# Attention results kept as features by tokens, split norms read from PSUM, and new instruction orders in a two-layer attention kernel

## The edit

The value products of the cross-attentions are laid out so that a product with a block of ones gives, in PSUM, the sum of the exponentials under each feature; VectorE takes its reciprocal and multiplies, and the result is the operand of the projection. Here the products contract over all 128 rows (two heads stacked) instead of 64. In self-attention VectorE spreads the row of sums over 32 partitions with a shuffle, takes the reciprocal and multiplies with a mask; the projection of a tile is four products (before two), of which three (`out3a`) can run ahead of the last quarter. The stages `out1` and `out2` and ScalarE's copies `pv` and `val` are gone. High part and whole of a split norm are both computed from PSUM, by either engine. The orders of all engines are new (among others, the context's keys and values of `xb` now come behind the self-attention), and so are the numbers from which the fixed filler counts are worked out.

```diff
-BY_ACT = ["lt:b1", "out2:xa"]
+BY_ACT = ["out2:xa"]
+
+HIGH_BY = {"a3": (ACT_, DVE_), "b1": (ACT_, ACT_), "b3": (ACT_, DVE_)}
+WHOLE_BY = {"a3": (ACT_, DVE_), "b1": (ACT_, ACT_), "b3": (ACT_, DVE_)}
...
-NEG_BY_ACT = (0,)
+NEG_BY_ACT = ()
...
+    ones_v = new("ones_v", [128, VW])
+    parity = new("parity", [128, 2])
...
-                nc.gpsimd.memset(vc[i][:], 1.0).then_inc(S("vc_set"), 1)
+                nc.gpsimd.memset(vc[i][:], 0.0).then_inc(S("vc_set"), 1)
+            nc.gpsimd.memset(ones_v[:], 0.0).then_inc(S("ones_zero"), 1)
+            pool.wait_ge(S("ones_zero"), 1)
+            for r in range(2):
+                nc.gpsimd.memset(ones_v[NK * r:NK * r + NK, HD * r:HD * r + HD], 1.0).then_inc(S("ones_set"), 1)
+            pool.wait_ge(S("ones_set"), 2)
...
-                        h = 4 * qd + j
-                        mm = nc.tensor.matmul(bank(pv)[VW * j:VW * j + VW, 0:Q], vx[:, kt, h * VS:h * VS + VW],
+                        a = (4 * qd + j) * VS - HD * (qd % 2)
+                        mm = nc.tensor.matmul(bank(pv)[VW * j:VW * j + VW, 0:Q], vx[:, kt, a:a + VW],
                                               probs[:, (KT * qd + kt) % NP, j % 2 * 2 + j // 2, :], start=(kt == 0), stop=last,
                                               tile_position=(0, VW * j))
...
+                    pe.wait_ge(S(f"v_even_{inst}"), 1)
                     for i in range(2 if inst == "xa" else 1):
                         drained(pe, (f"exp:{inst}:{m}:{i}:{c}" if inst == "xa" else f"exp:{inst}:{m}:{c}", b))
                     c_, n = columns(inst, c)
+                    pe.wait_ge(S("ones_set"), 2)
                     for j in range(4):
-                        for hl in range(2):
-                            h, r = 8 * m + 2 * j + hl, NK * hl
-                            mm = nc.tensor.matmul(o[VW * j:VW * j + VW, hl, 0:n], vc[inst][r:r + NK, h * VS:h * VS + VW],
-                                                  xprobs[inst, b][r:r + NK, m, j, c_], start=True, stop=True,
-                                                  tile_position=(r, VW * j))
+                        for n_, of in enumerate((vc[inst][:, 4 * m + j, :], ones_v[:])):
+                            mm = nc.tensor.matmul(o[VW * j:VW * j + VW, n_, 0:n], of, xprobs[inst, b][:, m, j, c_],
+                                                  start=True, stop=True, tile_position=(0, VW * j))
                     mm.then_inc(done(key), 1)
-                elif name == "out1":
-                    inst, t = rest[0], int(rest[1])
-                    o = claim(pe, key)
-                    for qd in range(4):
-                        drained(pe, (f"pv:sa:{qd}" if inst == "sa" else f"val:{inst}:{qd // 2}:{set_of(inst, t)}", b))
-                        src = o_sa[:, qd, :] if inst == "sa" else oc[inst, b][:, qd // 2, qd % 2, :]
-                        mm = nc.tensor.transpose(o[:, qd * 128:qd * 128 + 128], src[:, t * 128:t * 128 + 128], ident[:])
-                    mm.then_inc(done(key), 1)
-                elif name == "out2":
-                    inst, tiles = rest[0], sets(rest[0])[int(rest[1])]
-                    for t in tiles:
-                        drained(pe, (f"out1:{inst}:{t}", b))
-                    o = claim(pe, key)
-                    for f in range(F):
-                        for i, t in enumerate(tiles):
-                            mm = nc.tensor.transpose(o[:, f, i * 128:i * 128 + 128],
-                                                     o_rows[inst, b][:, t, f * 128:f * 128 + 128], ident[:])
-                    mm.then_inc(done(key), 1)
+                elif name == "out3a" or st.startswith("out3:sa"):
+                    t = int(rest[1])
+                    acc = (f"out3:sa:{t}", b)
+                    if name == "out3a":
+                        wait_weights(pe, "o1")
+                        o = claim(pe, acc)
+                        for qd in range(3):
+                            drained(pe, (f"pv:sa:{qd}", b))
+                    else:
+                        o = bank(acc)
+                        drained(pe, ("pv:sa:3", b), T - 1 - t)
+                    for qd in range(3) if name == "out3a" else (3,):
+                        mm = nc.tensor.matmul(o[:, 0:D], o_sa[:, qd, t * 128:t * 128 + 128], weight("o1", qd // 2, 0, D),
+                                              start=(qd == 0), stop=(qd == 3), skip_group_check=True)
+                    if name == "out3":
+                        mm.then_inc(done(acc), 1)
                 elif name == "out3":
                     inst, t = rest[0], int(rest[1])
                     wn = PROJ[inst]
                     wait_weights(pe, wn)
-                    drained(pe, (f"out2:{inst}:{set_of(inst, t)}", b))
+                    for m in range(F):
+                        drained(pe, (f"val:{inst}:{m}:{set_of(inst, t)}", b))
                     o = claim(pe, key)
                     product(o[:, 0:D], [(o_t[inst, b][:, kt, t * 128:t * 128 + 128], weight(wn, kt, 0, D))
                                         for kt in range(F)]).then_inc(done(key), 1)
...
+                    for r in range(2):
+                        p_ = slice(NK * r, NK * r + NK)
+                        v_ = vc[inst][p_, :, HD * r:HD * r + HD]
+                        src = o[p_, 0:D].rearrange("p (h d) -> p h d", d=HD)[:, r:H:2, :]
+                        if inst == "xa":
+                            ins = nc.scalar.copy(v_, src)
+                        else:
+                            ins = nc.scalar.mul(v_, src, delta("v2")[p_, :])
+                        ins.then_inc(release(key) if r else S(f"v_even_{inst}"), 1)
...
-                elif name == "lh":
-                    n = rest[0]
-                    drained(act, (f"lt:{n}:{rest[1]}", b))
+                elif name in ("hi", "whole"):
+                    n, f = rest[0], int(rest[2])
                     c_, w = columns(n, rest[1])
-                    f_ = slice(0, F if f"lt:{n}" in BY_ACT else 1)
-                    nc.scalar.copy(hi_t[n, b][:, f_, c_], full_t[n, b][:, f_, c_]).then_inc(S(f"hi_{n}{b}_{ACT_}"), 1)
+                    first = ("hi", "whole")[f]
+                    if name != first and HIGH_BY[n][f] != WHOLE_BY[n][f]:
+                        act.wait_ge(S(f"{first}_{n}{b}_{f}_{rest[1]}"), 1)
+                    o = filled(act, (f"lt:{n}:{rest[1]}", b))
+                    to = (hi_t if name == "hi" else full_t)[n, b]
+                    nc.scalar.activation(to[:, f, c_], o[:, f, 0:w], ACT.Identity, bias=col(f"{n}_b", f),
+                                         scale=col(f"{n}_g", f)).then_inc(S(f"{name}_{n}{b}_{f}_{rest[1]}"), 1)
...
-                elif name == "pv":
-                    o = filled(act, key)
-                    nc.scalar.copy(o_sa[:, int(rest[1]), :], o[:, 0:Q]).then_inc(release(key), 1)
-                elif name == "val":
-                    o = filled(act, key)
-                    c_, w = columns(rest[0], rest[2])
-                    nc.scalar.copy(oc[rest[0], b][:, int(rest[1]), :, c_], o[:, :, 0:w]).then_inc(release(key), 1)
-                elif name == "out2":
-                    o = filled(act, key)
-                    c_, w = columns(*rest)
-                    f_ = slice(0, F if stage(st) in BY_ACT else 1)
-                    nc.scalar.copy(o_t[rest[0], b][:, f_, c_], o[:, f_, 0:w]).then_inc(release(key), 1)
...
+                    nc.vector.tensor_reduce(parity[:], ident[:].rearrange("p (q r c) -> p r q c", q=4, r=2), AX.XY,
+                                            ALU.add).then_inc(S("parity_set"), 1)
...
+                elif name in ("hi", "whole"):
+                    n, f = rest[0], int(rest[2])
+                    c_, w = columns(n, rest[1])
+                    first = ("hi", "whole")[f]
+                    if name != first and HIGH_BY[n][f] != WHOLE_BY[n][f]:
+                        dve.wait_ge(S(f"{first}_{n}{b}_{f}_{rest[1]}"), 1)
+                    o = filled(dve, (f"lt:{n}:{rest[1]}", b))
+                    to = (hi_t if name == "hi" else full_t)[n, b]
+                    nc.vector.tensor_scalar(to[:, f, c_], o[:, f, 0:w], col(f"{n}_g", f), col(f"{n}_b", f), ALU.mult,
+                                            ALU.add).then_inc(S(f"{name}_{n}{b}_{f}_{rest[1]}"), 1)
                 elif name == "ll":
-                    n = rest[0]
-                    f = int(rest[2])
+                    n, f = rest[0], int(rest[2])
                     c_, w = columns(n, rest[1])
-                    dve.wait_ge(S(f"hi_{n}{b}_{half_of(f'lt:{n}', f)}"), int(rest[1]) + 1)
+                    dve.wait_ge(S(f"hi_{n}{b}_{f}_{rest[1]}"), 1)
+                    dve.wait_ge(S(f"whole_{n}{b}_{f}_{rest[1]}"), 1)
                     nc.vector.tensor_tensor(lo_t[n, b][:, f, c_], full_t[n, b][:, f, c_], hi_t[n, b][:, f, c_].bitcast(F32),
-                                            ALU.subtract).then_inc(S(f"lo_t_{n}{b}"), 1)
-                elif name == "lh":
```

(117 more changed lines are left out.)

163 lines of the change are left out of this document (77 added, 86 removed).

## What the kernel has to compute

```python
# layer 0: cross-attention and MLP
xn, yn = layernorm(x), layernorm(ctx)
q, k, v = xn @ Wq, *split(yn @ Wkv)
x = x + softmax(q k^T / 4) v @ Wproj + bproj
x = x + gelu(layernorm(x) @ W1 + b1) @ W2 + b2
# layer 1: every weight w first goes through an 8-bit fake quantisation with the min and max of w
n = layernorm(x);  x = x + softmax(q1(n) k1(n)^T / 4) v1(n) @ o1 + o1_b      # self-attention, 512 keys
n = layernorm(x);  x = x + softmax(q2(n) k2(ctx)^T / 4) v2(ctx) @ o2 + o2_b
h, g = split(ff1(layernorm(x)))
x = x + ff2(h * gelu(g))
```

## Baseline

| | |
|---|---|
| time, median of 3 runs | 146.86 us (145.91 to 147.88) |
| profiled execution, its own time | 145.64 us |
| its span on the slowest core (others) | 143.5 us (141.5 to 141.9) |
| mean granted TensorE clock, slowest core (others) | 0.976 (0.997 to 1.000) |
| TensorE busy, filler included | 136.3 us, 95% |
| of it filler (L1167, 112 instructions) | 18.4 us |
| VectorE busy | 106.0 us, 74% |
| ScalarE busy | 94.9 us, 66% |
| GpSimd busy | 66.2 us, 46% |

### One profiled run, no edit

How to read it: one execution, slowest core, us unless ns; L and a number is a source line. 1 busy time by engine, 2 the same in 40 slices (tenths; PEclk the granted TensorE clock), 3 DMA queues, 4 the chain that set the end, 5 groups by cost and what they waited for, 6 DMA issues and landing times.

```text
span 143.5 us, 3425 instructions; the slowest of 8 cores (141.5 to 143.5 us)
## 1 busy us (share of the span) xinstructions
PE 136.3 (95%) x1222; PEld 110.8 (77%) x1222; DVE 106.0 (74%) x238; ACT 94.9 (66%) x185; POOL 66.2 (46%) x119
## 2 busy tenths in 40 slices
PE   7899999999999999999999899999999999999992
PEld 7887674768899999987767666555687887889991
DVE  5878567887759999888999987698267622682872
ACT  4024668753789619987897775799612779658960
POOL 7301199951549988993054000000145973938300
PEclk9999999999999999999999975799999999999999
DMA  5899799993000000000000000000000000000002
GB/s 125 194 323 324 202 325 355 331 359 126 2 0 7 0 0 0 0 5 0 5 0 0 0 2 5 0 0 5 0 5 0 2 0 5 0 0 5 0 0 73
DMA packets 2767, 9.98 MB, mean 70 GB/s; under 512 B 448, under 2 KB 768, under 8 KB 2112
## 3 DMA queue, kind: packets, MB, share of 16 engines
q1 hardware_dynamic: 2672, 9.73, 21.7%
q10 hardware_dynamic: 80, 0.05, 0.1%
HBM read 9.51 MB, written 0.26 MB: 68 GB/s over the span
## 4 chain that ended last, share of the span: by engine, by line
PE 70%; DVE 14%; ACT 7%; issue 5%; POOL 3%; DVEq 0%; ACTq 0%; POOLq 0%
PE banks L1153 20%; PE banks L1450 8%; PE banks L1467 5%; PE banks L1384 4%; PE banks L1167 4%; PE banks L1319 3%; DVE negmax_of L1816 3%; ACT probs L1637 3%; PE banks L1409 3%; PE banks L1399 3%; PE banks L1479 3%; PE banks L1216 2%; PE banks L1287 2%; PE banks L1371 2%; PE banks L1274 2%
## 5 line engine op out<-in xcount | busy, mean ns | idle before, releaser
L1816 DVE TENSOR_REDUCE negmax_of<-banks 128x4 f32<-128x1024 f32 x16 | 19.2, 1220 | 1.6 <-PE banks L1274 1.3
L1167 PE MATMUL banks<-filler 128*128 128x128 f32 x112 | 18.4, 310 | 1.0 <-DVE filler L1671 1.0
L1167 PEld LDWEIGHTS banks<-filler 128*128 128x128 f32 x112 | 16.3, 219 | 1.9 <-DVE filler L1671 1.0
L1637 ACT ACTIVATE probs<-banks 128x1024 f32<-128x1024 f32 x16 | 15.3, 1033 | 3.3 <-PE banks L1319 3.2
L1080 POOL TENSOR_TENSOR xs<-xs,rows 128x256 f32<-128x256 f32 x16 | 11.4, 734 | 6.5 <-DVE lo_a L1778 3.6
L1088 POOL TENSOR_TENSOR w_lo<-w,w_hi 128x512 fp32r<-128x512 f32 x8 | 10.0, 1276 | 6.7 <-ACT w_hi L1504 6.7
L1119 POOL TENSOR_TENSOR qs<-extremes 128x8 f32<-128x8 f32 (+1 forms) x2 | 0.4, 201 | 26.5 <-DVE extremes L1950 26.5
L1094 POOL TENSOR_TENSOR hid_lo<-hid,hid_hi 128x256 fp32r<-128x256 f32 x16 | 11.6, 748 | 1.8 <-ACT hid_hi L1658 1.7
L1933 DVE TENSOR_REDUCE ext<-raw 128x1 f32<-128x1024 f32 (+2 forms) x10 | 11.8, 1204 | 0.5 <-DMA raw<-in_w_dram 0.5
L1931 DVE TENSOR_REDUCE ext<-raw 128x1 f32<-128x1024 f32 (+2 forms) x10 | 11.8, 1210 | 0.0
L1653 ACT ACTIVATE hid<-banks,vec 128x256 f32<-128x256 f32 x16 | 7.4, 474 | 5.2 <-PE banks L1153 5.1
(11 more groups left out here) (227 smaller groups left out, 378.9 us busy)
## 6 DMA issues: line engine op xcount, KB each, us to landing
raw<-in_w_dram SPq DMA_DIRECT2D x3, 1024.0 KB, 23.1
w<-in_w_dram SPq DMA_DIRECT2D x2, 1024.0 KB, 11.2
raw<-in_w_dram SPq DMA_DIRECT2D x4, 512.0 KB, 17.7
rows<-in_rows_dram SPq DMA_DIRECT2D x1, 640.0 KB, 14.5
xs<-in_x_dram SPq DMA_DIRECT2D x2, 256.0 KB, 4.7
w<-in_w_dram SPq DMA_DIRECT2D x2, 256.0 KB, 5.4
w<-in_w_dram SPq DMA_DIRECT2D x2, 192.0 KB, 5.4
out_dram<-xs SPq DMA_DIRECT2D x2, 128.0 KB, 1.8
```

The costliest lines, as they stand in the source:

```text
L1167: nc.tensor.matmul(o[:, 0:WARM_N], filler[:], filler[:], start=True, stop=True)
L1637: nc.scalar.activation(dst, o, ACT.Exp, scale=SCALE).then_inc(release(key), 1)
L1816: nc.vector.tensor_reduce(negmax_of[:, g, t, 4 * qd:4 * qd + 4].rearrange("p (h par) -> p par h", par=2), o.rearrange("p par (h k) -> p pa ...
```

## Forecast, written ahead of the run

Before the first MLP and from the self-attention maxima onward, a chain passing between engines was taken to set the order. Gains of 1.8, 1.8, 1, 1.6 and 0.3 us sum to 6.5, less 0.8 kept back: 141.2 us, range 138.2 to 144.8.

## Timing with the edit

The kernel now needs 9.7% more time.

The changed kernel takes 158.8 us (median of 6 runs, 158.2 to 163.9) against 146.4 us before: slower by 9.7%, ratio 1.0966 with a 95% interval of 1.0900 to 1.1032. The ratio is more than 158.8 / 146.4, since it leaves out executions in which the cores of one die stayed at a lower clock, while the two medians are of all six.

What follows compares the result with a forecast made beforehand.

Steps and rivals of the forecast that it cites:

- The sum for the first cross-attention: First cross-attention: transpositions and filler go (2.6 and 1.5 us), value products cost 2.3 us more; gain about 1.8 us.
- three VectorE passes over 128 columns, at about 0.28 us each: Self-attention, products to projection: these passes for each of two tiles, 1.9 us with hops instead of 3.7; gain 1.8 us.
- two passes of 0.28 us: Last cross-attention, products to projection: these on the last quarter and a projection, about 1.4 us instead of 3.6; gain 1.6 us.
- The rival named: VectorE takes on all normalisation, projections wait for costly reciprocals, no gain: 148 us; slower was given 0.06, within 2% 0.17.
- the sum said 6.5 us: Whole kernel: total gain of all terms, before 0.8 us was kept back for what collides in the new orders.
- 1.8 + 1.0 + 0.3: Gains: first cross-attention 1.8 us; ScalarE's copies and the keys and values move 1 us; high parts from PSUM at most 0.3.
- that move: Context's keys and values leave VectorE's stretch of maxima for the tail; with ScalarE's lost copies, another 1 us gained.
- up to 0.6 us more: Last cross-attention: added cost of the value products, set against the shorter tail; gain there 1.6 us.

## Review

### Why the prediction was wrong

The prediction was 141.2 us, 5.7 us under the 146.86 us of the page before, with 138.2 to 144.8 us; measured were 158.8 us against 146.4 us.

**The main cause** is the reciprocal over whole blocks. The change replaces a reciprocal of 16 columns (0.25 us) by reciprocals of 256 columns at 1.75 us and of 128 at 0.95 us, thirteen of them, 18.0 us of VectorE in all, and the projections wait for them. With plain copies of the same shapes in their place (which leaves the division out) the kernel took 141.6 us instead of 158.8, so they cost 17.2 us more than copies. With copies in the first cross-attention alone it took 151.2 us, with copies in self-attention alone 152.4 us: about 7 us for each, and some 3 us are left for the last cross-attention, where copies were not tried alone.

**The step that failed** is what the forecast put down for VectorE's passes. The larger part was put at nothing. The sum for the first cross-attention counted transpositions, filler and products and no VectorE time at all, though each batch now waits for two reciprocals and two multiplications, 4.3 us in a row; and of self-attention it counted the passes behind the last products, but not the three reciprocals of 256 columns ahead of them. These seven reciprocals are 12.3 of the 18.0 us. The passes that it did count were priced from a copy: "three VectorE passes over 128 columns, at about 0.28 us each" for self-attention and "two passes of 0.28 us" for the last cross-attention. For the shuffle (0.30 us) and the multiplications (0.29 and 0.35 us) that nearly holds; the reciprocal took 0.95 us. From the end of the products to the first addition of the projection self-attention took 3.7 us before, was forecast at 1.9 us, and took 4.5 us. The last cross-attention took 3.6 us before, was forecast at 1.4 us, and took 3.5 us; with copies it took 1.3 us. The trace of before had the price, in its groups of reciprocals over 16, 8 and 2 columns (mean ns of one behind the comma):

```profile
L1876 DVE RECIPROCAL rsum_xb<-banks 128x16 f32<-128x16 f32 x2 | 0.5, 253 | 5.4 <-PE banks L1409 5.4
L1960 DVE RECIPROCAL qs<-qs 128x8 f32<-128x8 f32 x1 | 0.2, 203 | 0.0
L1960 DVE RECIPROCAL qs<-qs 128x2 f32<-128x2 f32 x1 | 0.2, 155 | 0.0
```

From 8 to 16 columns that is 6 ns for each column, from 2 to 16 it is 7 ns. An estimate from these rows gives 1.0 us for 128 columns and 1.8 to 1.9 us for 256, close to the 0.95 and 1.75 us that were measured.

**The rival named** was this one: "a reciprocal over 256 columns costs a multiple of a copy, the projections wait for it". The multiple is 1.75 / 0.42 = 4.2. So the mechanism was seen, but left out of the sum; its time, 148 us, was far too low, and 0.06 for slower was too small for an unpriced operation of which the change adds thirteen, nearly all of them in the chain.

**What was missed: the clock.** The wait for a reciprocal is also a wait of TensorE, and behind it the granted clock was 0.50, 1.2 GHz, from 40 to 46 us on the slowest core, where before it was 1.00 on all cores in this stretch; the second projection took 3.75 us instead of 1.97. With filler multiplications in the first norm and ahead of these projections, all reciprocals left in, the kernel took 152.9 us, 5.9 us less, and no core was at half clock before 100 us. The fillers of the first norm alone took off 1.6 us of it (157.2 us): the new filler counts leave TensorE idle for 1.4 us there, and the clock fell on two of the eight cores of the profiled execution. What the reciprocals cost without the clock shows on cores that kept it: 149.1 us with reciprocals and these fillers against 136.8 us with copies and the fillers of the first norm, 12.3 us, somewhat less than the 13.8 us by which VectorE's rows differ. So of the 17.2 us about 12 are VectorE's time in the chain; the rest, about 5 us, is put down to the clock by this difference, since no run took the clock alone out of the self-attention.

**What held.** The transpositions, the filler between them and ScalarE's copies are gone. With copies for reciprocals, which are the passes as the forecast priced them, and with the clock kept up at the start, the kernel took 138.85 us, 4.1% or about 6 us under the kernel before on the same chip; the sum said 6.5 us. That it comes so near is in part luck. Something over 1 us of it is the clock, since the slowest core before had a mean clock of 0.976 (143.5 us): cores at full clock spanned 141.5 us before and 136.8 us here, 4.7 us. And the terms differ one by one. By the end of the products of self-attention such a core was 3.1 us ahead, as forecast (1.8 + 1.0 + 0.3). The tail of self-attention went from 3.7 to 2.5 us (forecast: 1.9). From there to the first product of the last cross-attention 1.1 us were lost (12.4 us before, 13.6 here), in the stretch into which the context's keys and values had been moved; the forecast counted that move as gain only. The products of the last cross-attention went from 1.28 to 1.96 us (forecast: up to 0.6 us more), its tail from 3.6 to 1.3 us (forecast: 1.4). What the new orders are worth by themselves was not tried.

### What to carry to other kernels

Price each operation from rows of that operation, per column (two widths in one trace give it), and count every pass that something waits for: a copy's row says nothing of a reciprocal. Where a normaliser is repeated over features to save a transposition, its reciprocal grows with the columns, here from 0.25 to 1.75 us; take the reciprocal in the layout in which the sums are fewest columns. And where a change makes TensorE wait, look at the granted clock behind the wait on every core: the slowest of eight sets the time, and filler helps only if the bank it writes is free before the wait ends; the nine filler multiplications that had to wait for their bank until then ran 3.9 us, and the kernel with them and six more in self-attention took 157.2 us, against 152.9 us without.

### What the runs showed of the hardware

- A reciprocal in float32 took VectorE 0.25 us for 16 columns, 0.95 us for 128 and 1.75 us for 256, for the two larger sizes the same from PSUM as from SBUF; that is (1.752 - 0.950) / 128 = 6.3 ns for each further column, where the copies from PSUM took (0.420 - 0.283) / 128 = 1.1 ns. The Trainium skill, "VectorE: DVE Perf Modes", section "First, the fixed hardware budget", says that the reciprocal is an iterative divide with a repeat count of 8. The trace agrees in so far as a further column costs nearly 6 times that of a copy; no run here shows the divide itself.
- The clock differs from core to core in one execution of one program. In the changed kernel's profiled execution spans went from 150.9 us (mean clock 0.987) to 156.4 us (0.945). In the kernel with copies for the reciprocals six fillers ahead of the first norm closed a spread of 136.5 to 140.0 us to 136.5 to 137.1 us. The same wait does not lower it on every core: ahead of the second projection of the first cross-attention TensorE stood idle for 3.1 us on core 1 as on core 6, and the clock behind it was 1.00 on core 1 (the projection took 1.96 us) and 0.50 on core 6 (3.75 us). The Trainium skill, "TensorE: Matmul & The Clock Gate", section "What's actually happening", has the gate follow recent activity and knows two levels, 1.2 and 2.4 GHz; the trace of core 6 agrees, with 0.50 and 1.00 in the windows behind and ahead of the idle 3.1 us.
